# Flamingo block with routed experts on one core: block numbers read by one load of many registers, and paired blocks' weights fetched from ScalarE's queue

## What was changed

The packed words go. VectorE writes one table in SBUF with, for each group of four units, three lines of five whole numbers: row block, output place, expert (three for the whole units, two for the pair). SyncE reads the first two lines (ten registers) at the first unit of a group, and no longer unpacks words; ScalarE, VectorE and TensorE each read the five experts of a group at its first unit, where they had read one or two at each unit. The pair's first-layer weights are fetched from ScalarE's queue, for the first group ahead of the units and for each later one behind the GELU of the paired unit before. The checks of bounds at run time are skipped for these reads, and the address arithmetic takes the registers as they are. The constants lose one line.

```diff
--- before.py
+++ after.py
@@ -54,12 +54,17 @@
+    HALF_ROWS = (E + 1) * AREA
     OUT_CODES = 128
+    UNIT_CODES = HALF_ROWS // P
-    TABLE = 6
+    TABLE = 7
...
@@ -162,10 +166,8 @@
-        block_code, block_out = (sb(f"block_{n}", [1, SLOTS]) for n in ("code", "out"))
-        block_pairs = sb("block_pairs", [1, 2, NW])
-        block_words = sb("block_words", [1, 2 * 4 * NW], I32)
-        block_expert = sb("block_expert", [1, 2 * SLOTS], I32)
+        block_free = sb("block_free", [1, SLOTS])
+        block_table = sb("block_table", [1, 2 * NW, 3, NX + 1], I32)
...
@@ -431,27 +433,18 @@
                     sp.wait_ge(spare_in, 4 * 16)
                 if u == 0:
                     sp.wait_ge(w1_ready, PIECES)
-                at = half * 4 * NW + v // NX
                 if v % NX == 0:
-                    word = sp.value_load(block_words[0:1, at:at + 1], min_val=0, max_val=(1 << 24) - 1)
-                    codes[u] = word % 256
-                    codes[u + 1] = word // (1 << 8) % 256
-                    codes[u + 2] = word // (1 << 16)
+                    _, codes[u // NX] = nc.values_load_multi_w_load_instructions(block_table[0:1, u // NX, 0:2, :], engines=[mybir.EngineType.SP],
+                                                                                 min_val=0, max_val=UNIT_CODES - 1,
+                                                                                 skip_runtime_bounds_check_because=UNIT_BOUND)
                 if u >= NX:
                     sp.wait_ge(turned, u - NX + 1)
                 if not paired(u):
-                    sp.dma_start(x_rows[u % NX], xd[half][bass.ds(codes[u] * BLK, BLK), :].rearrange("(p c) d -> p c d", c=BC)).then_inc(rows_in[u % NX], 16)
+                    code = nc.s_assert_within(codes[u // NX][v % NX], 0, UNIT_CODES // 2 - 1, skip_runtime_bounds_check_because=WHOLE_BOUND)
+                    sp.dma_start(x_rows[u % NX], xd[half][bass.ds(code * BLK, BLK), :].rearrange("(p c) d -> p c d", c=BC)).then_inc(rows_in[u % NX], 16)
                     return
-                word = sp.value_load(block_words[0:1, at + NW:at + NW + 1], min_val=0, max_val=(1 << 18) - 1)
-                codes[u] = (word % 512, word // 512)
                 for i in range(2):
-                    sp.dma_start(x_rows[PAIRED][:, i, :], xd[half][bass.ds(codes[u][i] * P, P), :]).then_inc(rows_in[PAIRED], 16)
-                if u >= NX:
-                    sp.wait_ge(l1_done, (u - NX + 1) * CR)
-                for i in range(2):
-                    of = half * SLOTS + NF + v // NX * 2 + i
-                    e = sp.value_load(block_expert[0:1, of:of + 1], min_val=0, max_val=E - 1)
-                    sp.dma_start(pair_w1[:, i], w1_chunks[:, bass.ds(e * CR + CS, CR), :]).then_inc(pair_w1_in, 16)
+                    sp.dma_start(x_rows[PAIRED][:, i, :], xd[half][bass.ds(codes[u // NX][PAIRED + i] * P, P), :]).then_inc(rows_in[PAIRED], 16)
...
-            outs = {}
+            def out_at(u, i=0):
+                return nc.s_assert_within(codes[u // NX][NX + 1 + u % NX + i], 0, OUT_CODES - 1, skip_runtime_bounds_check_because=OUT_BOUND) * P
 
             def store_rows(u):
-                half, v = divmod(u, NB)
-                at = half * 4 * NW + 2 * NW + v // NX
-                if v % NX == 0:
-                    word = sp.value_load(block_words[0:1, at:at + 1], min_val=0, max_val=(1 << 21) - 1)
-                    outs[u] = word % OUT_CODES
-                    outs[u + 1] = word // OUT_CODES % OUT_CODES
-                    outs[u + 2] = word // (OUT_CODES * OUT_CODES)
+                half = u // NB
                 sp.wait_ge(y_ready, u + 1)
                 if not paired(u):
-                    sp.dma_start(yd[half][bass.ds(outs[u] * P, BLK), :].rearrange("(p c) d -> p c d", c=BC), y_rows[u % NY]).then_inc(rows_out[u % NY], 16)
+                    sp.dma_start(yd[half][bass.ds(out_at(u), BLK), :].rearrange("(p c) d -> p c d", c=BC), y_rows[u % NY]).then_inc(rows_out[u % NY], 16)
                     return
-                word = sp.value_load(block_words[0:1, at + NW:at + NW + 1], min_val=0, max_val=(1 << 14) - 1)
-                outs[u] = (word % OUT_CODES, word // OUT_CODES)
                 for i in range(2):
-                    sp.dma_start(yd[half][bass.ds(outs[u][i] * P, P), :], y_rows[PAIRED][:, i, :]).then_inc(rows_out[PAIRED], 16)
+                    sp.dma_start(yd[half][bass.ds(out_at(u, i), P), :], y_rows[PAIRED][:, i, :]).then_inc(rows_out[PAIRED], 16)
...
@@ -844,12 +830,21 @@
+            experts_of = {}
+
+            def read_experts(q):
+                if q % NW == 0:
+                    act.wait_ge(table_ready, TABLE * (q // NW + 1))
+                _, experts_of[q] = nc.values_load_multi_w_load_instructions(block_table[0:1, q, 2, :], engines=[mybir.EngineType.Activation],
+                                                                            min_val=0, max_val=E - 1, skip_runtime_bounds_check_because=EXPERT_BOUND)
+
+            def load_pair_w1(q):
+                for i in range(2):
+                    act.dma_start(pair_w1[:, i], w1_chunks[:, bass.ds(experts_of[q][PAIRED + i] * CR + CS, CR), :]).then_inc(pair_w1_in, 16)
+
             def gelu(u):
                 half, v = divmod(u, NB)
-                if v == 0:
-                    act.wait_ge(table_ready, TABLE * (half + 1))
-                at = half * SLOTS + (NF + v // NX * 2 if paired(u) else v - v // NX)
-                of = [act.value_load(block_expert[0:1, at + i:at + i + 1], min_val=0, max_val=E - 1) for i in range(2 if paired(u) else 1)]
+                of = experts_of[u // NX][v % NX:v % NX + 2 if paired(u) else v % NX + 1]
...
@@ -872,6 +867,8 @@
             x2T_leaves(NG - 2)
             lead_rows(0)
             lead_rows(1)
+            read_experts(0)
+            load_pair_w1(0)
             onT_leaves(B - 2)
@@ -890,6 +887,9 @@
                     pad_rows(1, 10 + (u - 18) // 2)
                 if u + 2 < NU and not paired(u + 2):
                     lead_rows(u + 2)
+                if paired(u) and u + 1 < NU:
+                    read_experts(u // NX + 1)
+                    load_pair_w1(u // NX + 1)
...
@@ -1095,24 +1095,23 @@
                     nc.vector.tensor_scalar(block_at[:, SLOTS:SLOTS + NT], unit_iota, slot_of[:, 2:3], filled[:, 2:3], ALU.is_equal, ALU.mult).then_inc(at_ready, 1)
                 else:
                     dve.wait_ge(table_done, h + 1)
-                    words = block_words[:, h * 4 * NW:(h + 1) * 4 * NW].rearrange("a (n w) -> a n w", n=4)
                     code, expert, unit = (ps[0:1, i * SLOTS:(i + 1) * SLOTS] for i in range(3))
-                    nc.vector.scalar_tensor_tensor(block_out[:], code, 0.0, spare_outs, ALU.is_equal, ALU.mult).then_inc(code_step, 1)
-                    nc.vector.tensor_tensor(block_code[:], code, spare_codes, ALU.add).then_inc(code_step, 1)
-                    nc.vector.tensor_scalar(block_expert[:, h * SLOTS:(h + 1) * SLOTS], expert, float(E - 1), None, ALU.add).then_inc(table_ready, 1)
-                    dve.wait_ge(code_step, h * 4 + 1)
-                    nc.vector.tensor_tensor(block_out[:], unit, block_out[:], ALU.add).then_inc(code_step, 1)
-                    for i, (of, size, pair_size) in enumerate(((block_code, 1 << 8, 1 << 9), (block_out, OUT_CODES, OUT_CODES))):
-                        dve.wait_ge(code_step, h * 4 + 2 + i)
-                        by_word = of[:, 0:NF].rearrange("a (w k) -> a w k", k=3)
-                        by_pair = of[:, NF:SLOTS].rearrange("a (w k) -> a w k", k=2)
-                        nc.vector.scalar_tensor_tensor(words[:, 2 * i + 1], by_pair[:, :, 1], float(pair_size), by_pair[:, :, 0], ALU.mult, ALU.add).then_inc(table_ready, 1)
-                        ins = nc.vector.scalar_tensor_tensor(block_pairs[:, i], by_word[:, :, 1], float(size), by_word[:, :, 0], ALU.mult, ALU.add)
-                    ins.then_inc(code_step, 1)
-                    dve.wait_ge(code_step, h * 4 + 4)
-                    for i, (of, size) in enumerate(((block_code, 1 << 8), (block_out, OUT_CODES))):
-                        by_word = of[:, 0:NF].rearrange("a (w k) -> a w k", k=3)
-                        nc.vector.scalar_tensor_tensor(words[:, 2 * i], by_word[:, :, 2], float(size * size), block_pairs[:, i], ALU.mult, ALU.add).then_inc(table_ready, 1)
+
+                    def of_wholes(line):
+                        return line[:, 0:NF].rearrange("a (w k) -> a w k", k=PAIRED)
+
+                    def of_units(line):
+                        return line[:, NF:SLOTS].rearrange("a (w k) -> a w k", k=2)
+
+                    rows_at, outs_at, expert_at = (block_table[:, h * NW:(h + 1) * NW, i] for i in range(3))
+                    nc.vector.scalar_tensor_tensor(block_free[:], code, 0.0, spare_outs, ALU.is_equal, ALU.mult).then_inc(code_step, 1)
```

(51 more changed lines are left out.)

## The computation

```python
def reference(x, ctx_1024, g_xattn, g_ffn, ...):
    x = x + jnp.tanh(g_xattn[0]) * xattn(_layernorm(x), ctx_1024, ctx_1024, w_q, w_k, w_v, w_o)
    x = x + jnp.tanh(g_ffn[0]) * ffn(_layernorm(x), sW1, sb1, sW2, sb2, rW1, rb1, rW2, rb2, gW, gb)
    return x

def ffn(x, sW1, sb1, sW2, sb2, rW1, rb1, rW2, rb2, gW, gb):
    # _expert_stack: gelu(x @ W1[e] + b1[e]) @ W2[e] + b2[e]; 256 hidden columns per routed expert, 512 shared
    shared_enc = _expert_stack(x, sW1, sb1, sW2, sb2).sum(0)
    weights = jax.nn.softmax(x @ gW + gb, axis=-1)
    topv, topi = jax.lax.top_k(weights, 3)
    gated = (jax.nn.one_hot(topi, 15) * topv[..., None]).sum(axis=-2)
    router_out = _expert_stack(x, rW1, rb1, rW2, rb2)
    return shared_enc + jnp.einsum('ebtd,bte->btd', router_out, gated) + x
```

## The kernel as it stood

| | us |
|---|---|
| median of 3 runs (lowest, highest) | 452.46 (451.43, 453.78) |
| the profiled execution, its own time | 452.01 |
| its span in the trace | 450.2 |
| TensorE busy | 375.8 (83%) |
| VectorE busy | 281.5 (63%) |
| ScalarE busy | 260.4 (58%) |
| GpSimd busy | 226.8 (50%) |

### Its profile

The page is one execution under the profiler, slowest core; times in us unless marked ns, Lnnn a source line. Parts: engine busy times, 40 slices in busy tenths (PEclk is TensorE's granted clock), DMA queues, the critical chain, the costliest instruction groups (busy, mean ns, idle before and its releaser), DMA issues.

```text
span 450.2 us, 12569 instructions
## 1 busy us (share of the span) xinstructions
PE 375.8 (83%) x3716; PEld 328.8 (73%) x3716; DVE 281.5 (63%) x961; ACT 260.4 (58%) x592; POOL 226.8 (50%) x245
## 2 busy tenths in 40 slices
PE   3379999999999999999887866696877788999940
PEld 1267878788888888789877866596866777999940
DVE  6256777879788897766554534264754343477962
ACT  4338989889898968776543333253544344664500
POOL 6750120367676665727745410017755454777772
PEclk9859999999999999999998888798999899999985
DMA  4669475767736484345554443345655564233322
GB/s 134 143 176 255 134 206 136 238 177 254 191 115 180 155 269 157 114 148 161 171 153 151 147 127 100 116 130 164 173 160 154 148 167 127 54 99 87 86 75 70
DMA packets 67049, 67.53 MB, mean 150 GB/s; under 512 B 9764, under 2 KB 57636, under 8 KB 66984
## 3 DMA queue, kind: packets, MB, share of 16 engines
q1 hardware_dynamic: 59544, 53.05, 40.4%
q0 software_dynamic: 6352, 13.02, 10.2%
q10 hardware_dynamic: 1088, 0.67, 0.6%
HBM read 38.49 MB, written 27.85 MB: 147 GB/s over the span
## 4 chain that ended last, share of the span: by engine, by line
PE 43%; SPq 12%; DMA 11%; POOL 10%; issue 9%; DVE 9%; ACT 2%; DVEq 1%; ACTq 1%; POOLq 0%
PE psum L1449 8%; POOL k_heads L683 8%; PE psum L1466 6%; DMA w_raw<-rows_by_expert 6%; PE psum L1612 5%; PE psum L1429 3%; PE psum L1587 3%; DVE max_cols L970 3%; PE psum L1572 2%; POOL q_stack L683 2%; PE psum L1396 2%; SPq L454 2%; PE psum L1439 2%; SPq L453 2%; SPq L562 2%
## 5 line engine op out<-in xcount | busy, mean ns | idle before, releaser
L621 POOL DMA_INDIRECT rows_by_expert<-xn_all,row_of x96 | 95.3, 993 | 63.8 <-ACT probs L764 23.6
L859 ACT ACTIVATE probs<-psum,b1c 128x256 f32<-128x256 f32 (+1 forms) x160 | 59.0, 430 | 44.3 <-PE psum L1592 26.5
L683 POOL DMA_INDIRECT k_heads<-outs_by_unit,back_row x60 | 57.4, 956 | 35.5 <-issue 14.6
L1612 PE MATMUL psum<-w_all,probs 128*128 x512 | 73.4, 290 | 1.0 <-DVE probs L1150 1.0
L764 ACT ACTIVATE probs<-psum 77x512 f32<-77x512 f32 x128 | 68.9, 590 | 3.0 <-PE psum L1449 1.7
L1612 PEld LDWEIGHTS psum<-w_all,probs 128*128 128x128 f32 x512 | 68.2, 206 | 1.2 <-issue 1.2
L970 DVE TENSOR_REDUCE max_cols<-psum 128x4 fp32r<-128x312 f32 x128 | 55.2, 472 | 7.3 <-PE psum L1429 6.8
L1150 DVE TENSOR_TENSOR probs<-psum,probs 128x256 f32<-128x256 f32 (+1 forms) x80 | 28.2, 369 | 49.5 <-PE psum L1612 26.4
L1572 PE MATMUL psum<-ident_sb,w_raw 128*128 128x128 f32 x128 | 27.5, 300 | 33.6 <-DMA w_raw<-rows_by_expert 32.2
L1449 PE MATMUL psum<-q_stack,k_heads 128*77 128x128 f32 x512 | 54.2, 243 | 0.8 <-ACT q_stack L756 0.5
L1449 PEld LDWEIGHTS psum<-q_stack,k_heads 128*77 128x77 f32 x512 | 43.8, 151 | 13.0 <-issue 5.6
(11 more groups left out here) (189 smaller groups left out, 777.6 us busy)
## 6 DMA issues: line engine op xcount, KB each, us to landing
w_raw<-rows_by_expert SPq DMA_DIRECT2D x48, 128.0 KB
outs_by_unit<-probs SPq DMA_DIRECT2D x48, 128.0 KB, 2.2
q_stack<-q_split SPq DMA_DIRECT2D x21, 256.0 KB
pair_w<-in_w_chunks SPq DMA_DIRECT2D x32, 128.0 KB
q_split<-q_parts SPq DMA_DIRECT2D x7, 512.0 KB, 4.3
k_heads<-k_split SPq DMA_DIRECT2D x90, 39.0 KB
k_split<-w_all SPq DMA_DIRECT2D x8, 312.0 KB, 2.6
x_all<-in_x SPq DMA_DIRECT2D x8, 256.0 KB, 5.9
```

The lines of the kernel that those rows point to most:

```text
L621: nc.gpsimd.indirect_dma_start(xd[half][:, :], bass.IndirectOffsetOnAxis(ap=row_of[:, r, m:m + 1], axis=0), xn2_all[:, r * GB + m // K, :] ...
L683: nc.gpsimd.indirect_dma_start(back[j][:, k * GB + b, :], None, yd[half][0:UNITS * P, :], bass.IndirectOffsetOnAxis(ap=back_row[:, j, b * ...
L859: ins = nc.scalar.activation(hid[u % 2][:, c, i * size:(i + 1) * size], psum[:, 2 + c, i * size:(i + 1) * size], ACT.Gelu, bias=b1c[:, bas ...
L1612: ins = nc.tensor.matmul(psum[:, 4 + u % 2 * 2, b * P:(b + 1) * P], hid[u % 2][:, c, b * P:(b + 1) * P], w2_all[:, bass.ds(experts_of[u][b ...
```

## Forecast, written ahead of the run

SyncE's queue was taken to bound the kernel at 10.84 us per four units; after the change TensorE's 8.8 us plus stalls gives 9.1 us, saving 1.75 us in 16 groups, 28 us: 425 us, range 415 to 439.

## Timing with the edit

Run time went down by 6.7%.

The changed kernel takes 422.88 us (median of 4 runs, 420.04 to 427.66) against 451.94 us before: a ratio of 0.933, 95% interval 0.927 to 0.939. The profiled execution took 420.04 us. Ratios leave out runs over 1.5% above the fastest of the same kernel (427.66 us here, 434.67 us in one experiment); medians do not.

The account below looks back on a forecast made before the run.

Parts of the forecast that it names:

- the prediction's first step: SyncE's queue sets the pace where the change acts: four units take 10.84 us through it without a gap.
- The predicted saving: Groups of four units: 1.75 us less in each of 16 groups, 28 us in all.
- the sum: Time for four units: 10.84 us on SyncE's queue before, 9.1 us after with TensorE's 8.8 us and some stalls.
- the load eats 2.7 us and about 2 us of unpacking stay saved: SyncE's ten-register load: at 0.27 us per register it costs 2.7 us, still saving about 2 us of unpacking.
- the stated 6.5 to 9: SyncE's queue after the change: it was to need 6.5 to 9 us for four units.
- take over as the limit: TensorE, at 8.8 us for four units, becomes the limit in place of SyncE's queue.
- The rival: ScalarE and TensorE, first to second layer: register loads and weight issues add 0.8 us per group, 465 us; slower: chance 0.03.
- The tail moved forward whole: GpSimd's gathers after the last store, one at 381.83 before, were to start earlier as a whole.
- The 1 or 2 us: The first half's gathers have less time under the second half's units, which may hold back 1 or 2 us.

## Looking back

### Why the prediction was right

- **Main cause: SyncE's queue had more work for four units than any other engine had, and the change took it below the computing engines.** That this queue set the pace was the prediction's first step, and it held. Before, ten row transfers of about 0.59 us (6 us), four reads of packed words at 0.575 us (2.3 us) and the pair's two expert reads and two fetches (2.6 us) fill the 10.84 us from read to read in a group without rows of zeros; the queue waited 4.9 us for results in the whole stretch (200 to 380 us). After, ten transfers of 0.55 us and one load of ten registers (2.24 us) make 7.7 us, and the queue waits 21.8 us for results. Groups of four units went from 11.39 to 9.34 us over 15 groups: 30.9 of the 32.0 us of span.
- **Shown by taking the change apart.** With only the computing engines' reads changed the kernel took 449.8 us, within the uncertainty of 451.0 us before. With only the fetch moved to ScalarE's queue it took 433.5 us; with everything but the moved fetch, 432.3 us, and TensorE waited 21.8 us for rows again. All of it gave 422.9 us in one series and 425.3 us in another. The parts overlap: each alone takes about 18 us off, together 25 to 29 us, because the limit passes to the computing engines on the way. Not taken apart is SyncE's new form of reading itself (one load, no unpacking, no checks of bounds).
- **The predicted saving, 28 us from 1.75 us in each of 16 groups, was 29 us (25 us in the repeat), but it was not spread so.** Thirteen of the 15 groups (one of them with two transfers of zeros) went from 10.72 to 9.16 us, 1.6 us each, close to the 10.84 and 9.1 us of the sum. The other two, in which SyncE also sends four transfers of zeros each, went from 31.5 to 21.0 us together and gave 10.5 of the 30.9 us. The sum took them as like the others, so that the total came out close is partly luck.
- **In these two groups SyncE's queue stayed the limit.** Four transfers of zeros and two reads add about 3.5 us to the 7.7 us (an estimate from 0.59 and 0.57 us for each), over the computing engines' 9 us; measured were 11.5 and 13.5 us from read to read, where it had been 15.6 and 15.9 us.
- **The step that failed: "the load eats 2.7 us and about 2 us of unpacking stay saved".** A register costs 0.22 us, so ten cost 2.24 us, and the four reads of packed words had cost 4 x 0.575 = 2.3 us: the one load saves next to nothing. Of each 0.575 us the read itself was 0.27 us and the check of its bounds with the gaps 0.3 us; unpacking was not in it, but in the register operation of each address, which fell from 86 to 46 ns. Unpacking was thus 0.4 us for ten addresses, not 2 us. The rest of the saving is the 2.6 us that left the queue with the fetch, of which the two expert reads with their checks were 1.1 us. Where the fetch was put back, one load of two registers did for them (0.47 us). The sum came out because the queue's new total, 7.7 us, lay inside the stated 6.5 to 9 and below the computing engines' 9 us, so its exact size did not matter.
- **TensorE was said to take over as the limit; it did together with ScalarE, and the clock was not in the sum.** In the changed kernel TensorE was busy for 87% of 283 to 340 us and waited 11.5 us for ScalarE (200 to 350 us). Whether ScalarE's load and issues, which stand between its copy and its GELU, cost time there stays open. Before, TensorE waited for rows (27.7 us in 15 waits, 200 to 350 us) and its granted clock was 0.91 on the average of the stretch; eight matmuls of layer 2 took 1.71 us on the chain at the lower of the two levels (1.2 GHz) against 0.89 us at the higher (2.4 GHz). After, the wait for rows is 2.6 us and the clock 1.00. Some of the gain may thus be TensorE's own, by the clock; no run separates it.

```profile
250.41 1.71 PE psum L1612 x8
```

- **The rival, loads of registers and weight issues in TensorE's and ScalarE's path that stretch each group by 0.8 us, did not turn the result round, but the wait is real.** Single checked reads beside the moved fetch left TensorE waiting 21.9 us for ScalarE; with the five-register load it waited 11.5 us. That kernel took 433.5 us, 8 to 11 us more than the full change, but SyncE's queue differs between the two as well, so the price of the wait is not shown.
- **The tail moved forward whole**, as predicted: 68.4 us from the first gather behind the last store to the end before, 68.8 us after. The 1 or 2 us that the gathers of the first half might have held back did not show.
- The Trainium skill says in "DMA: Bandwidth & Descriptors", section "Issuing engines are not separate DMA queues", that transfers issued by several engines run on the same 16 DMA engines and that spreading them saves only the issuing sequencer's time. The trace agrees: the bytes stayed (67.53 and 67.45 MB), 4.2 MB passed from SyncE's queue to ScalarE's, and what was gained was 2.6 us of SyncE's queue for four units.

### What to carry to other kernels

Add up a queue's work for one round of the loop (reads, register operations, assertions, issues) and compare it with the round's length: here it filled the whole 10.84 us, on a queue that never shows as busy. Do it for the rounds with extra work too: two such groups gave a third of the gain, and in them the queue is still the limit. Moving two fetches to a queue with idle time and reading registers in one load did much the same each, and less together than their sum, as the limit passed on. Four checked reads of packed words (2.3 us) cost as much as one unchecked load of ten registers (2.24 us), and half of the former was the checks: packed words read without checks would need about 1.5 us by an estimate from these rows (four reads of 0.27 us and 0.4 us of unpacking), but no run tried it. A fetch moved to another queue must still be asked for early: two units later TensorE waited 15 us at the layer that needs the weights.

### What was not expected of the hardware

- A load of many registers is one instruction but costs by the register: 0.27 us for one, 0.47 for two, 1.13 for five, 2.24 for ten. The Trainium skill gives a floor of about 600 ns for a `tensor_load` in "DMA: Bandwidth & Descriptors", section "Latency and other measured facts"; here one register took 0.27 us on SyncE, and the measurement decides.
- ScalarE's register load can run beside the engine's own copy: in the changed kernel's chain it shows with 0.75 us behind the copy (0.39 us), while its full length is 1.13 us, so it began with the copy.
- The same fetch of 128 KB, with its two issues put two units later, took 4.55 us to land in one place and 2.02 us in another; a row load took 2.13 us. Row loads, stores and gathers were issued around the slow one, but that they slowed it is not shown.
